# Hand-written orders for the first five and the last steps of a two-layer graph attention kernel, with early and late graphs in other PSUM banks and the small parameters packed

**Profiler page.** One profiled execution on the slowest core, in us unless ns is written; L12 is line 12 of the kernel. 1 busy time (PEld: TensorE's weight loads), 2 busy tenths in 40 slices (PEclk: granted clock), 3 DMA queues, 4 the chain that ended last, 5 costly groups with the idle time before them and its releaser, 6 DMA issues.

```text
span 587.6 us, 15734 instructions
## 1 busy us (share of the span) xinstructions
PE 537.0 (91%) x5312; PEld 450.7 (77%) x5312; DVE 427.0 (73%) x912; ACT 406.4 (69%) x904; POOL 460.6 (78%) x683
## 2 busy tenths in 40 slices
PE   1288899999999999999999999999999999999774
PEld 1176888888888888878888888888888888886442
DVE  1236778887888888878888878878887887886542
ACT  1445767778767877777777778777777777775333
POOL 8235788888889888888888898888887899866445
PEclk9999999999999999999999999999999999999879
DMA  6126657656656666756666665676666666546601
GB/s 170 51 56 173 152 133 183 163 153 171 165 152 166 173 156 166 182 144 171 169 165 161 168 166 151 173 179 171 154 155 165 161 172 155 133 125 147 148 19 36
DMA packets 70335, 87.42 MB, mean 149 GB/s; under 512 B 10480, under 2 KB 45680, under 8 KB 70256
## 3 DMA queue, kind: packets, MB, share of 16 engines
q1 hardware_dynamic: 70256, 86.42, 57.8%
HBM read 26.62 MB, written 8.39 MB: 60 GB/s over the span
## 4 chain that ended last, share of the span: by engine, by line
PE 78%; SPq 6%; POOL 4%; issue 4%; DVE 3%; DMA 3%; ACT 2%; POOLq 0%; DVEq 0%; ACTq 0%
PE F L763 27%; PE S L860 11%; PE T L892 10%; PE O L916 8%; PE D L903 8%; PE X L763 8%; SPq L231 5%; PE X L797 3%; DMA stacks<-shift_rows 2%; DVE top L685 1%; POOL stacks L295 1%; PE X L787 1%; PE X L847 1%; PE X L872 1%; POOL pT L383 1%
## 5 line engine op out<-in xcount | busy, mean ns | idle before, releaser
L685 DVE TENSOR_REDUCE top<-S 128x2 f32<-128x512 f32 x256 | 177.1, 692 | 60.2 <-PE S L860 54.4
L383 POOL TENSOR_TENSOR pT<-pT,wT 128x512 f32<-128x512 f32 x128 | 164.3, 1293 | 7.5 <-ACT pT L531 4.2
L860 PE MATMUL S<-stacks 98*128 98x256 f32 x512 | 113.1, 302 | 3.1 <-DVE top L685 2.8
L531 ACT ACTIVATE T<-T 128x512 f32<-128x512 f32 x128 | 75.1, 587 | 46.3 <-PE T L892 46.2
L892 PE MATMUL T<-stacks 100*128 100x256 f32 x512 | 96.3, 290 | 8.2 <-DMA stacks<-shift_rows 4.0
L531 ACT ACTIVATE pT<-T 128x512 f32<-128x512 f32 x128 | 76.1, 595 | 38.6 <-PE T L892 38.5
L693 DVE TENSOR_TENSOR pT<-T,wT 128x512 f32<-128x512 f32 x128 | 87.9, 687 | 8.8 <-ACT T L531 5.3
L860 PEld LDWEIGHTS S<-stacks 98*128 98x128 f32 x512 | 78.8, 191 | 19.8 <-issue 15.2
L892 PEld LDWEIGHTS T<-stacks 100*128 100x128 f32 x512 | 74.2, 189 | 12.2 <-DVE pT L693 5.6
L903 PE MATMUL D<-pT,ones 128*32 128x256 f32 x1024 | 71.0, 396 | 0.9 <-DVE pT L693 0.9
L916 PE MATMUL O<-pT,V 128*32 128x256 f32 x1024 | 68.9, 387 | 0.0
(11 more groups left out here) (98 smaller groups left out, 1510.7 us busy)
## 6 DMA issues: line engine op xcount, KB each, us to landing
stacks<-parts SPq DMA_DIRECT2D x384, 128.0 KB, 2.4
x_in<-in_x SPq DMA_DIRECT2D x32, 256.0 KB, 3.2
adj_nat<-in_adj SPq DMA_DIRECT2D x32, 256.0 KB, 2.9
adj_tr<-in_adj_T SPq DMA_DIRECT2D x32, 256.0 KB, 3.0
out<-y_out SPq DMA_DIRECT2D x32, 256.0 KB, 2.8
stacks<-c_rows SPq DMA_DIRECT2D x32, 16.0 KB
stacks<-shift_rows SPq DMA_DIRECT2D x32, 16.0 KB
w<-in_L_gnn_W_fc SPq DMA_DIRECT2D x1, 256.0 KB, 2.8
```

What stands on the lines that cost most here:

```text
L383: nc.gpsimd.tensor_tensor(pT[:, h, :, :], pT[:, h, :, :], wT[k % 2][:, :, :], ALU.mult).then_inc(pooled_sb, 1)
L531: nc.scalar.activation(dst, halves(T[h % 2][:, :]), ACT.Exp).then_inc(e_sb, 1)
L685: nc.vector.tensor_reduce(top1[k % 2][:, :, column:column + 1], halves(S[:, :]), AX.X, ALU.max).then_inc(top1_sb, 1)
L860: op = pe.matmul(halves(S[:, :])[:, t, :], stacks[k % 2][0:SHIFT_ROW, 0, r, g, P * t:P * t + P], stacks[k % 2][0:SHIFT_ROW, 1, r, g, :], s ...
```

**Old kernel.**

- measured time: 591.2 us, median of 3 (588.49 to 592.67)
- profiled execution, its own time: 589.38 us
- its span: 587.6 us
- TensorE matmul busy: 537.0 us, 91%
- GpSimd busy: 460.6 us, 78%
- VectorE busy: 427.0 us, 73%
- ScalarE busy: 406.4 us, 69%
- chain that ended last, by engine: PE 78%, SP's sequencer 6%, POOL 4%, issue 4%

**Reference program.**

```python
# layer 0
feat_proj = feats @ W_fc + b_fc
q, k = feat_proj @ w_q + b_q, feat_proj @ w_k + b_k
masked = q + k^T + (1.0 - adj) * -1e9
masked = where(masked >= 0, masked, 0.01 * masked)
x = softmax(masked) @ feat_proj + feats
# layer 1, per head h of 8
Q, K, V = x @ W_q + b_q, x @ W_k + b_k, x @ W_v + b_v
scores = Q_h @ K_h^T / sqrt(32) + a_i + c_j + b_g + log(adj + 1e-9)   # a = x @ w_g[:D], c = x @ w_g[D:]
out = softmax(scores) @ V_h + x
```

**Change tried.** The loop keeps its order for steps 5 to 28. The steps before it and from 29 on are written out as one flat list of calls for each engine, in which calls of neighbouring steps are interleaved in other orders. The functions called are the same, with other banks and waits. Several banks are chosen by graph: the layer 0 projections of graphs 1 and 2 go to T and to O with D, and the layer 0 transposes and combination of these graphs to T1 and D. The scores of graphs 0 and 31 alternate between S and a second bank. The transposed scores of graph 31 go round four banks, and two heads of graph 30 are in F. In graph 31 GpSimd weights heads 0 and 4 alone, VectorE the other six, and VectorE also makes the last addition. The small parameters are laid out on the host as `rows0` and `columns` and come in three transfers from ScalarE's queue; each weight has its own semaphore. The memset of stacks[1] and the subtraction that gives w0_lo are on VectorE instead of GpSimd.

```diff
+LAST_POOL_HEADS = (0, 4)
+        def fp_bank(k):
+            return {1: T, 2: OD}.get(k, F)
+        def x_bank(k):
+            return {1: T1, 2: D}.get(k, X[:, :])
+        def s_bank(k, h):
+            if h % 2 == 1 and k == 0:
+                return O
+            if h % 2 == 1 and k == BATCH - 1:
+                return F_Q
+            return S[:, :]
+        def t_bank(k, h):
+            if k == BATCH - 2 and h % 4 == 3:
+                return F_K
+            if k == BATCH - 1 and h % 4 >= 2:
+                return (F_K, F_Q)[h % 4 - 2]
+            return (T0, T1)[h % 2]
...
# GpSimd: one of the two memsets of stacks, and w0_lo, leave it
-            for n, s in enumerate(stacks):
-                pool.wait_ge(s_const, 2 + n)
-                nc.gpsimd.memset(s[STACK:P, :, :, :, :].bitcast(F32), 1.0).then_inc(s_const, 1)
-                nc.gpsimd.tensor_tensor(w0_lo[:, :, :], w0[:, :, :], w0_hi[:, :, :].bitcast(F32), ALU.subtract).then_inc(s_w0lo, 1)
+            nc.gpsimd.memset(stacks[0][STACK:P, :, :, :, :].bitcast(F32), 1.0).then_inc(s_const[0], 1)
...
# ScalarE: packed parameters, and the order of its first calls
+            act.dma_start(row0[:, 0:2, :], rows0[0:2, :].partition_broadcast(P)).then_inc(s_rows, 16)
+            act.dma_start(row0[:, 2:3, :], rows0[2:3, :].partition_broadcast(P)).then_inc(s_rows, 16)
+            act.dma_start(cols[:, :], columns).then_inc(s_cols, 16)
...
+            x_high(0)
+            w0_high()
+            x_high(1)
+            fp_high(0)
+            wq_high()
+            fp_high(1)
+            wk_high()
+            leak(0)
...
# VectorE: its first calls, and the last addition
+            def fill_rows():
+                nc.vector.memset(stacks[1][STACK:P, :, :, :, :].bitcast(F32), 1.0).then_inc(s_const[1], 1)
+            fill_rows()
+            u_columns()
+            w0_low()
+            split_u()
...
+            def add_x1(k):
+                dve.wait_ge(y_sb, count(k + 1))
+                dve.wait_ge(x1b_sb, count(k + 1))
+                nc.vector.tensor_tensor(y_out[k % 2][:, :, :], y_out[k % 2][:, :, :], x1b[k % 2][:, :, :], ALU.add).then_inc(last_yout_sb, 1)
...
# TensorE: waits of scores
-                if k >= 1 or h >= 1:
+                if k == 0 and h == 1:
+                    pe.wait_ge(fplo_sb, count(3))
+                    pe.wait_ge(qk_sb, count(3))
+                elif k == BATCH - 1 and h == 1:
+                    pe.wait_ge(v_sb, count(k + 1))
+                    pe.wait_ge(ac_sb, count(k + 1))
+                elif k in (0, BATCH - 1) and h >= 2:
+                    pe.wait_ge(top1_sb, count(k, HEADS, h - 1))
+                elif k >= 1:
                     pe.wait_ge(top1_sb, count(k, HEADS, h))
...
# TensorE: the beginning of its first list
+            prepare()
+            project0(0, 0)
+            project0(0, 1)
+            project0(1, 0)
+            project0(1, 1)
+            key_row(0)
+            key_row(1)
+            transpose_p0(0)
+            transpose_p0(1)
+            combine0(0, 0)
+            combine0(0, 1)
+            combine0(1, 0)
+            combine0(1, 1)
+            keys(0, 0)
...
# TensorE: the end of its last list
+            scores(31, 6)
+            scores(31, 7)
+            scores_t(30, 2)
+            scores_t(30, 3)
+            weigh_values(29, 1, 0)
+            weigh_values(29, 1, 1)
+            shift_row(31)
+            scores_t(30, 4)
...
+            scores_t(31, 7)
+            denominators(31, 0, 0)
+            denominators(31, 0, 1)
+            weigh_values(31, 0, 0)
+            weigh_values(31, 0, 1)
+            denominators(31, 1, 0)
+            denominators(31, 1, 1)
+            weigh_values(31, 1, 0)
+            weigh_values(31, 1, 1)
```

More of the change, by code:

```diff
@@ L279, in step @@
                 if has(k - 6):
                     store(k - 6)
-            over_graphs(step)
+            for k in range(FIRST, LAST):
+                step(k)
+            load_x(29)
+            stack_c(25)
+            stack(25, 1)
+            stack(25, 2)
+            stack_shift(24)
+            stack(25, 3)
+            load_adj(29)
+            load_adjT(25)
+            stack(26, 0)
+            store(23)
+            stack_c(26)
+            load_adj(30)
+            stack(26, 1)
+            stack_shift(25)
@@ new lines, in _ @@
+            stack(26, 2)
+            load_adjT(26)
+            load_x(30)
+            stack(26, 3)
+            stack(27, 0)
+            stack(27, 1)
+            stack_c(27)
+            stack(27, 2)
+            stack_shift(26)
+            stack(27, 3)
+            load_adjT(27)
+            load_x(31)
+            store(24)
+            stack(28, 0)
+            store(25)
+            stack_c(28)
+            load_adj(31)
+            stack(28, 1)
+            stack_shift(27)
+            stack(28, 2)
@@ new lines, in _ @@
+            load_adjT(28)
+            stack(28, 3)
+            stack(29, 0)
+            stack(29, 1)
+            stack_c(29)
+            stack(29, 2)
+            stack_shift(28)
+            stack(29, 3)
+            stack(30, 0)
+            store(26)
+            stack(30, 1)
+            load_adjT(29)
+            stack_c(30)
+            stack_shift(29)
+            stack(30, 2)
+            stack(30, 3)
+            store(27)
+            load_adjT(30)
+            stack(31, 0)
+            stack(31, 1)
@@ L282, in _ @@
+            stack(31, 2)
+            stack_c(31)
+            stack(31, 3)
+            load_adjT(31)
+            stack_shift(30)
+            stack_shift(31)
+            store(28)
+            store(29)
+            store(30)
+            store(31)
             for half in stored:
@@ new lines, in _ @@
+            x_low(1)
+            penalize(0)
+            penalize(1)
+            add_bfc(1)
+            normalize(0)
+            normalize(1)
+            x1_low(0)
+            add_bfc(2)
+            x_low(2)
+            penalize(2)
+            x1_low(1)
+            add_bfc(3)
+            split_c(0)
+            normalize(2)
+            x_low(3)
+            add_bv(0)
+            x_low(4)
+            split_c(1)
+            x1_low(2)
+            penalize(3)
+            shift(0)
@@ new lines, in step @@
+                shift(k - 4)
+                x_low(k)
+            for k in range(FIRST, LAST):
+                step(k)
+            normalize(27)
+            penalize(28)
+            add_bfc(28)
+            add_eps(24)
+            add_x1(23)
+            add_bv(25)
+            weigh(24, 0)
+            weigh(24, 2)
+            split_c(26)
+            weigh(24, 4)
+            x1_low(27)
+            weigh(24, 6)
+            shift(25)
+            x_low(29)
+            normalize(28)
@@ new lines, in _ @@
+            weigh(26, 2)
+            split_c(28)
+            x1_low(29)
+            weigh(26, 4)
+            weigh(26, 6)
+            shift(27)
+            x_low(31)
+            add_eps(27)
+            normalize(30)
+            penalize(31)
+            add_x1(26)
+            add_bv(28)
+            weigh(27, 0)
+            weigh(27, 2)
+            split_c(29)
+            add_eps(28)
+            x1_low(30)
+            add_bfc(31)
+            weigh(27, 4)
+            shift(28)
+            weigh(27, 6)
@@ new lines, in _ @@
+            w0_high()
[5 more added lines that the diff above has]
+            leak(0)
+            shift_0(0)
+            exp0(0)
+            leak(1)
+            shift_0(1)
+            exp0(1)
+            p0T_high(0)
+            p0T_high(1)
+            x1_high(0)
+            x1_high(1)
+            x_high(2)
+            k_high(0)
+            q_high(0)
+            wv_high()
+            fp_high(2)
+            copy_v(0)
@@ new lines, in step @@
+                exp(k - 5, 0)
+                exp(k - 5, 1)
+                copy_v(k - 3)
+                exp(k - 5, 2)
+                exp(k - 5, 3)
+                x_high(k)
+                exp(k - 5, 4)
+                exp(k - 5, 5)
+                x1_high(k - 2)
+                fp_high(k - 1)
+                copy_c(k - 3)
+                exp(k - 5, 6)
+                exp(k - 5, 7)
+                leak(k - 1)
+            for k in range(FIRST, LAST):
+                step(k)
+            shift_0(27)
@@ new lines, in _ @@
+            exp0(27)
+            copy_shift(24)
+            q_high(26)
+            k_high(26)
+            log_d(23)
+            reciprocal_d(23)
+            p0T_high(27)
+            exp(24, 0)
+            exp(24, 1)
+            copy_v(26)
+            exp(24, 2)
+            exp(24, 3)
+            x_high(29)
+            exp(24, 4)
+            exp(24, 5)
+            x1_high(27)
+            fp_high(28)
+            copy_c(26)
+            exp(24, 6)
+            exp(24, 7)
+            leak(28)
@@ new lines, in _ @@
+            shift_0(28)
+            exp0(28)
+            copy_shift(25)
+            q_high(27)
+            k_high(27)
```

(349 more changed lines are left out.)

907 lines of the change are left out of this document (586 added, 321 removed).

**Effect.** Change in run time: -2.8%.

The changed kernel takes 574.91 us (median; 573.67 to 575.52) where the kernel before takes 590.75 us. That is 15.8 us by the medians. The ratio, which is not simply the quotient of the two medians, is 0.9718, with a 95% interval of 0.9679 to 0.9757: 16.7 us faster. The prediction was 573 us, with a range of 564 to 582 us.

What follows compares the result with a forecast made beforehand. The prediction took TensorE to bound the kernel's middle, leaving only its idle time at both ends to gain: 10.5 + 7 + 1.8, about 19 us, rounded to 18, so 591.2 - 18 = 573 us, range 564 to 582 us.

Steps and rivals of the forecast that it cites:

- Nothing can be gained in the middle, where TensorE is full: Middle of the kernel: TensorE busy 148.88 of 150 us from 330 to 480 us, loop order kept, so no gain.
- The start gives 10.5 us: Start of the kernel: of 28.6 us of TensorE idle time 18 us stay, so 10.5 us are saved.
- the first product: Start: with one memset moved to VectorE and w0_lo off GpSimd, TensorE's first product comes at about 8 us.
- Two graphs at once leave 6 of 11 us idle in the second part: Start, 12.2 to 28.0 us: two graphs projected at once into separate banks leave about 6 of 11 us idle.
- 4 of the last 5.3 us of idle time in the start remain: Start, after 28.0 and until 62.5 us: some 4 us of TensorE's 5.3 us of idle time remain.
- Less idling at the end gives 7 us: End of the kernel: of 17.2 us of TensorE idle time, 7 us are saved.
- The clock gives back 1.8 us: End: granted clock 0.83 over 21.3 us of products; less idling wins back half of 3.6 us, counted as 1.8 us.
- The extra banks let TensorE run ahead at the end: End: a second bank for scores and four for transposed scores let TensorE run ahead of VectorE, within the 7 us.
- The 1.3 us taken off in rounding for new waits: Whole kernel: the summed saving of about 19 us was rounded to 18 us for new waits in the fixed orders.
- 8.8 us had been counted: End of the kernel: 7 us saved by less idling, plus 1.8 us from the clock.

**Why the prediction came out right in total and wrong in several of its terms.**

The measured outcome, 590.75 to 574.91 us, comes from TensorE's idle time at the two ends: 13.3 of the 13.9 us between the two traces. The larger part is the end, where freed PSUM banks and new orders of calls together cut the idle time from 17.2 to 10.1 us; in the start the first shift row comes 5.4 us earlier, of which moving the preparation of the layer 1 weights out of the first graph's chain gives 3.2 us by itself; what the rest owes to the second graph in flight and to the loads was not separated. With the new start alone the kernel took 584.64 us (7.6 us less by its ratio), with the new end alone 581.57 us (9.4 us less), and together they gain 16.7 us.

- **Nothing can be gained in the middle, where TensorE is full: right.** TensorE was busy for 148.88 of 150 us from 330 to 480 us before and for 147.74 us after. Over the whole loop the trace gained 1.3 us.
- **The start gives 10.5 us: too large.** It gave 5.4 us in the trace up to the first transposed row of shifts, with which the loop's first step begins (62.06 us before, 56.67 us after), and 6.3 to 7.6 us in the timed runs. The step that failed is the first product, forecast at 8 us and found at 12.35 us (12.19 us before). The prediction had it wait for GpSimd's memsets and its two subtractions. In the trace before, graph 0's input was behind seven parameter transfers on SyncE's queue, its cast began only at 10.09 us when it had landed, and GpSimd, with all else done, sat idle for 0.73 us before the last subtraction. With the input landing then, relieving GpSimd could not bring the product to 8 us. In the changed kernel the input is early (cast at 6.57 us), but W_fc landed 7.2 us after its issue, against 2.8 us before, and from there VectorE needed 3.9 us of sums, subtractions and a cast before the product could start. The prediction's sum had no term for either. With the loads behind W_fc held back it landed after 5.1 us, the first product came at 10.05 us and the loop began 2.3 us earlier.
- **Two graphs at once leave 6 of 11 us idle in the second part: right in size (5.3 us left), half wrong in cause.** Moving only the preparation of the layer 1 weights behind the first graph's exponentials, with no second graph and no new bank, already started the first combination at 25.08 us instead of 28.02 us, and gained 3.4 us. The prediction named both and gave the weight to the second graph.
- **4 of the last 5.3 us of idle time in the start remain: wrong.** 6.7 us remained, with new waits of 1 to 1.5 us for the low parts of the layer 1 input and for the layer 1 weights. That two graphs now ask for the same engines in turn is the likely reason; no run shows it.
- **Less idling at the end gives 7 us: right.** From the shift row of graph 24 to the end TensorE's idle time fell from 17.2 to 10.1 us, 7.1 us, with the same products in it.
- **The clock gives back 1.8 us: not seen in the traces.** TensorE's busy time in that stretch was 116.4 us before and after. The timed runs give the new end 9.4 us. The traced execution of the kernel before had a higher mean granted clock (0.991) than its 27 others on record (0.967 to 0.989), against 0.987 to 0.991 in the changed kernel's four, so in most executions some of the clock may have come back. That stays open.
- **The extra banks let TensorE run ahead at the end: half of the cause.** Without the new orders they do little. With the new orders and the old banks the kernel took 588.28 us, more than the 584.64 us of the new start with neither; with the new banks and the old orders 582.7 us, which its ratio does not tell from neither. With both it took 574.91 us. The idle time from graph 24's shift row on was 16.9, 16.6, 15.6 and 10.1 us in this order. The last graph's own split between GpSimd and VectorE is 1.5 to 3.7 us of that by time, 1.8 us of idle time.
- **The total was partly luck.** The start was overestimated by 3 to 5 us. The 1.3 us taken off in rounding for new waits, and an end that was timed at 9.4 us where 8.8 us had been counted, made up for part of it, so the total missed by only 2 us.

**What to carry to other kernels.**

Where a software pipeline is full in its middle, add up the bottleneck engine's idle time at its ends and ask of each piece what ended it. First move what is merely in the way: here one preparation moved behind a softmax gave 3.4 us. At the end, freed banks pay little unless an order uses them, and an order that counts on them loses without them (582.7 us with the banks alone, 588.28 us with the order alone, 574.91 us with both); so try them as a pair. A transfer that everything waits for should be issued ahead of the others; here holding the others back until it had landed moved the first product from 12.35 to 10.05 us. And compare the ends of two traces by idle time over the same products, since the busy time of the same end varied from 114.3 to 121.6 us here.

**What the runs showed of the hardware.**

- **A 128x4 cast on VectorE took 1.23 us with GpSimd's subtraction beside it and 0.15 us without.** In the changed kernel GpSimd had begun the subtraction of graph 1's input at 10.52 us, the cast began at 10.82 us and ended when GpSimd did; with the loads held, the same cast met an idle GpSimd. The Trainium skill, page "SBUF — State Buffer", section "Who interferes with whom", says that casts on VectorE that use both port pairs and GpSimd exclude each other, and that whoever issues first holds the shared ports for its whole instruction. The trace agrees in that the cast ended with GpSimd's subtraction, with 1.1 us as the price on the path to the first product.
- **The transfer of one 256 KB tensor took 2.8 us when issued first, 7.2 us behind another and among many, and 5.1 us with SyncE's later loads held back.** The small parameters beside it came from ScalarE's queue and all other loads from SyncE's. The Trainium skill, page "DMA: Bandwidth & Descriptors", section "Issuing engines are not separate DMA queues", says that transfers of all issuing engines run on the same 16 DMA engines and interleave. The traces agree: with SyncE's later loads held back, the second and the third transfer of ScalarE's queue also landed sooner, after 4.5 instead of 6.5 us and after 4.9 instead of 6.9 us.
- **The column of the granted clock does not always show the rate at the start.** It reads 1.00 from 28 to 30 us in the trace before, yet the 12 products of the first combination took 2.93 us there, and 12 products of the same kind 1.42 us at 41.09 us. In the changed kernel the column reads 0.50 (1.2 of 2.4 GHz) from 22 to 26 us, after TensorE had been busy for 0.41 us of the 4 us ahead, and nine of the twelve products of its first combination start 0.21 us apart, the same half rate as before (0.12 us apart at full rate). So the half rate there is no new cost of the change, though the column alone would say so.
